# A wavelet channel mix on one core: eight early images, seven 2 MB places, a first spread without a pick, and a last pair that comes and goes by rows

**Trace summary.** One profiled execution on the slowest core, in us unless ns is written; L12 is line 12 of the kernel. 1 busy time (PEld: TensorE's weight loads), 2 busy tenths in 40 slices (PEclk: granted clock), 3 DMA queues, 4 the chain that ended last, 5 costly groups with the idle time before them and its releaser, 6 DMA issues.

```text
span 1986.0 us, 47541 instructions
## 1 busy us (share of the span) xinstructions
PE 1899.1 (96%) x19621; PEld 828.9 (42%) x19621; DVE 823.8 (41%) x931; ACT 484.0 (24%) x1055; POOL 73.2 (4%) x131
## 2 busy tenths in 40 slices
PE   8999999999999899999999999999999999999996
PEld 5666666666666564332232232232232232222221
DVE  2222222222222345555555555544444444444443
ACT  2233232332332451131121121121121121122110
POOL 1000000000000000000000000000000000000000
PEclk9999999999999999999999999999999999999998
DMA  9999999999999898999999999999999999999997
GB/s 377 408 415 422 420 421 422 421 422 422 421 422 422 321 403 339 417 423 429 431 432 428 430 432 431 430 432 431 430 432 432 430 431 432 429 429 426 426 424 318
DMA packets 79802, 827.13 MB, mean 416 GB/s; under 512 B 8864, under 2 KB 8864, under 8 KB 13216
## 3 DMA queue, kind: packets, MB, share of 16 engines
q1 hardware_dynamic: 62208, 573.00, 69.0%
q0 software_dynamic: 17568, 253.76, 30.2%
HBM read 558.29 MB, written 268.44 MB: 416 GB/s over the span
## 4 chain that ended last, share of the span: by engine, by line
PE 51%; DMA 42%; issue 2%; DVE 2%; SPq 2%; ACT 0%; POOLq 0%; ACTq 0%; DVEq 0%
PE ps L569 22%; DMA x_sb<-x 18%; DMA out<-x_sb 11%; PE ps L416 10%; DMA out<-work 9%; PE ps L546 6%; PE ps L429 4%; DMA work<-x 4%; PE ps L556 3%; PE ps L507 2%; PE ps L502 2%; SPq L333 1%; PE ps L440 1%; DVE x_sb L822 1%; PE ps L448 1%
## 5 line engine op out<-in xcount | busy, mean ns | idle before, releaser
L822 DVE TENSOR_TENSOR x_sb<-ps,x_sb 128x1024 f32<-128x1024 f32 x340 | 412.2, 1223 | 413.2 <-PE ps L569 224.8
L569 PE MATMUL ps<-work,const 128*64 128x512 f32 x1920 | 440.6, 601 | 17.2 <-DVE x_sb L822 11.2
L569 PE MATMUL ps<-spread_sb,const 128*64 128x512 f32 x1920 | 438.9, 599 | 16.1 <-DVE x_sb L822 9.3
L416 PE MATMUL ps<-x_sb,const 32*32 32x512 f32 x8192 | 286.3, 597 | 22.5 <-DMA x_sb<-x 19.6
L822 DVE TENSOR_TENSOR work<-ps,work 128x1024 f32<-128x1024 f32 x172 | 208.4, 1223 | 204.2 <-PE ps L569 108.1
L546 PE MATMUL ps<-const,pick 128*84 128x512 f32 x512 | 275.7, 621 | 1.0 <-issue 1.0
L429 PEld LDWEIGHTS ps<-const,work 128*128 128x128 f32 x2048 | 246.0, 192 | 52.1 <-ACT work L612 37.7
L569 PEld LDWEIGHTS ps<-work,const 128*64 128x64 f32 x1920 | 130.2, 139 | 318.9 <-issue 273.1
L569 PEld LDWEIGHTS ps<-spread_sb,const 128*64 128x64 f32 x1920 | 129.2, 138 | 317.7 <-issue 269.8
L429 PE MATMUL ps<-const,work 128*128 128x84 f32 x2048 | 255.0, 277 | 0.0
L612 ACT COPY work<-ps 128x512 f32<-128x512 f32 x256 | 131.4, 600 | 416.4 <-PE ps L416 416.4
(11 more groups left out here) (42 smaller groups left out, 525.5 us busy)
## 6 DMA issues: line engine op xcount, KB each, us to landing
x_sb<-x SPq DMA_DIRECT2D x256, 1024.0 KB, 10.1
x_sb<-x POOLq DMA_DIRECT2D x80, 2048.0 KB, 15.4
out<-x_sb SPq DMA_DIRECT2D x80, 2048.0 KB, 35.7
work<-x POOLq DMA_DIRECT2D x40, 2048.0 KB, 15.3
out<-work SPq DMA_DIRECT2D x40, 2048.0 KB, 35.9
work<-w_full SPq DMA_DIRECT2D x30, 896.0 KB, 6.7
out<-x_sb SPq DMA_DIRECT2D x10, 1024.0 KB, 8.2
work<-x SPq DMA_DIRECT2D x6, 1024.0 KB, 5.6
```

The source lines that it names most:

```text
L416: last = nc.tensor.matmul(ps[to:to + TILE, m], const[part, A3H + TILE * r:A3H + TILE * r + TILE], x_sb[part, GROUP * a + m, r], start=r == ...
L569: last = nc.tensor.matmul(ps[64 * h:64 * h + 64, 2 + k], const[:, SH + P * k + u:SH + P * k + P:2], spread(c - u + h), start=True, stop=True)
L822: nc.vector.tensor_tensor(part, ps[:, 2 + 2 * half:4 + 2 * half], part, ALU.add).then_inc(added[half], 1)
```

**Timings so far.**

| | us |
|---|---|
| time, median of 3 (lowest, highest) | 1988.36 (1987.88, 1989.85) |
| profiled execution: its own time | 1987.64 |
| profiled execution: span | 1986.0 |
| TensorE busy | 1899.1 (96%) |
| VectorE busy | 823.8 (41%) |
| ScalarE busy | 484.0 (24%) |

**Reference program.**

```python
yl, yh = dwt2(x, 4)             # x: 8 x 32 x 512 x 512 fp32, 12 taps, 4 levels, symmetric padding
yl = einsum('bixy,ioxy->boxy', yl, w_yl)                    # coarsest level: 42 x 42, mixed over channels
yh[-1] = einsum('bicxy,iocxy->bocxy', yh[-1], w_yh)         # its three high bands likewise
out = idwt2(yl, yh)             # the finer bands go through unchanged
```

**Change tried.**

- Eight early images in place of six. Images 6 and 7 of them lie over the last weight chunk and the diagonal blocks and are asked for when the last piece is mixed. The reloads of slots 6 and 7 go.
- Seven places in place of six: four in the slots, three in the work memory. The 120 pairs are 17 rounds of seven and one pair more.
- That last pair is loaded as two transfers of 1 MB, one per image, and stored as one of 1 MB and two of 0.5 MB.
- On the way to the first image, the first five sixths of the last step's coefficients are staged before the last piece is mixed, and the last sixth is staged straight from PSUM. The first spread reads `delta` directly, without a pick.
- The staging memory of later batches moves onto an early image's memory, with a wait of ScalarE for two early stores.
- TensorE's and ScalarE's last turn runs in the loop and so spreads two images that do not exist.

```diff
-EARLY = 6
-PLACES = 6
+EARLY = 8
+PLACES = 7
+ROUNDS2 = PAIRS // PLACES
...
-        place[3:3] = [work[:, e:e + 2 * IMAGE].rearrange("p (r w) -> p r w", w=SIZE) for e in (0, AT_W)]
+        place += [work[:, e:e + 2 * IMAGE].rearrange("p (r w) -> p r w", w=SIZE) for e in (0, AT_W, AT_W + 2 * IMAGE)]
...
-        stage = work[:, at:at + STEPS * Q * ROWS].rearrange("p (v r) -> p v r", v=STEPS)
+        stage = work[:, AT_EARLY:AT_EARLY + STEPS * Q * ROWS].rearrange("p (v r) -> p v r", v=STEPS)
...
-            for k in range(3):
+            for k in range(SLOTS // 2):
                 pool.wait_ge(x_stored[2 * k], 16)
                 pool.wait_ge(x_stored[2 * k + 1], 16)
                 load_pair(k, k)
-            refill(6)
-            refill(7)
-            for k, e in ((3, 0), (4, 3)):
+            for k, e in ((4, 0), (5, 3), (6, 5)):
                 pool.wait_ge(early_stored[e], 16)
                 pool.wait_ge(early_stored[e + 1], 16)
                 load_pair(k, k)
-            pool.wait_ge(x_stored[6], 32)
-            pool.wait_ge(x_stored[7], 32)
-            load_pair(5, 5)
-            with pool.Fori(1, PAIRS // PLACES) as i:
+            with pool.Fori(1, ROUNDS2) as i:
                 for k in range(PLACES):
                     pool.wait_ge(pair_stored[k], 16 * i)
                     load_pair(k, PLACES * i + k)
+            pool.wait_ge(pair_stored[0], 16 * ROUNDS2)
+            for u in range(2):
+                pool.dma_start(place[0][:, 4 * u:4 * u + 4], x_pairs[0, :, 4 * u:4 * u + 4]).then_inc(last_loaded[u], 16)
...
             for e in range(3, EARLY):
-                piece_mixed(PIECES - RING + e - 3)
-                piece_mixed(PIECES - RING + e - 2)
+                piece_mixed(min(PIECES - RING + e, PIECES + 1) - 3)
+                piece_mixed(min(PIECES - RING + e, PIECES + 1) - 2)
                 load_early(e)
...
+            sp.wait_ge(added[1], IMAGES)
+            sp.dma_start(out_pairs[0, :, 0:4], place[0][:, 0:4]).then_inc(last_stored, 16)
+            for half in range(2):
+                sp.wait_ge(added[half], IMAGES + 1)
+                rows = slice(4 + 2 * half, 6 + 2 * half)
+                sp.dma_start(out_pairs[0, :, rows], place[0][:, rows]).then_inc(last_stored, 16)
...
+            def first_spread():
+                pe.wait_ge(d_copied, STEPS + IDLE + 1)
+                nc.tensor.matmul(ps[0:ROWS, 0], delta[0:ROWS, CHANNELS - SLOTS], const[0:ROWS, SW:SW + SIZE],
+                                 start=True, stop=True).then_inc(s_done[0], 1)
...
-            with pe.Fori(TURNS - TURNS_BATCH, TURNS - 1) as t:
+            with pe.Fori(TURNS - TURNS_BATCH, TURNS) as t:
                 turn2(t)
-            turn2(TURNS - 1, last=True)
...
+            def copy_last_first():
+                n = U * (PARTS - 1)
+                act.wait_ge(mixed_copied, RING + PIECES - 1)
+                act.wait_ge(d_done, ROUNDS)
+                nc.scalar.copy(first_stage[:].rearrange("p (q r) -> p q r", q=Q)[:, :, 0:n],
+                               mix_sb[:, FULL, :, 0:n, BATCH - 1])
+            def copy_last_piece():
+                k, n = PIECES - 1, U * (PARTS - 1)
+                act.wait_ge(mixed[k % 2], k // 2 + 1)
+                (_, of), = sums_of(k)
+                nc.scalar.copy(first_stage[:].rearrange("p (q r) -> p q r", q=Q)[:, :, n:ROWS],
+                               of[:, :, :, BATCH - 1]).then_inc(first_staged, 1)
...
+                    if batch is not None and c == 0:
+                        act.wait_ge(early_stored[2], 16)
+                        act.wait_ge(early_stored[EARLY - 1], 16)
...
+            for u in range(2):
+                dve.wait_ge(last_loaded[u], 16)
+                add(IMAGES - 2 + u, place[0][:, 4 * u:4 * u + 4])
```

More of the change, by code:

```diff
@@ L54 @@
 IDLE = ROUNDS + 1 - STEPS
-EARLY = 6
-PLACES = 6
+EARLY = 8
+PLACES = 7
 PAIRS = IMAGES // 2 - SLOTS
+ROUNDS2 = PAIRS // PLACES
+assert PAIRS == PLACES * ROUNDS2 + 1
 WARM = 9
@@ L202, in wavelet_mix_kernel @@
         place = [x_sb[:, 2 * s:2 * s + 2].rearrange("p h r w -> p (h r) w") for s in range(SLOTS // 2)]
-        place[3:3] = [work[:, e:e + 2 * IMAGE].rearrange("p (r w) -> p r w", w=SIZE) for e in (0, AT_W)]
-        APART = -(-(AT_W + IMAGE * (EARLY - 3) - 2 * IMAGE) // ROWS)
+        place += [work[:, e:e + 2 * IMAGE].rearrange("p (r w) -> p r w", w=SIZE) for e in (0, AT_W, AT_W + 2 * IMAGE)]
+        APART = -(-(AT_W + 4 * IMAGE - 2 * IMAGE) // ROWS)
         at = 2 * IMAGE + (APART + CHANNELS) * ROWS
@@ L207, in wavelet_mix_kernel @@
         AT_SPREAD = AT_EARLY - 2 * SIZE
-        assert at + STEPS * Q * ROWS <= AT_SPREAD and AT_DIAG + 2 * 4 * U * QB <= AT_SPREAD
+        assert max(at, AT_W + IMAGE * (EARLY - 3), AT_DIAG + 2 * 4 * U * QB) <= AT_SPREAD
         more_spread = work[:, AT_SPREAD:AT_EARLY].rearrange("p (a w) -> p a w", a=2)
-        stage = work[:, at:at + STEPS * Q * ROWS].rearrange("p (v r) -> p v r", v=STEPS)
+        assert STEPS * Q * ROWS <= IMAGE
+        stage = work[:, AT_EARLY:AT_EARLY + STEPS * Q * ROWS].rearrange("p (v r) -> p v r", v=STEPS)
         ps = ctx.enter_context(nc.psum_tensor("ps", [P, 8, 512], F32))
@@ L250, in wavelet_mix_kernel @@
         x_loaded = sems("x_loaded", SLOTS)
-        reloaded = [None] * EARLY + sems("reloaded", SLOTS - EARLY)
         h_done = sems("h_done", HALVES)
@@ L281, in wavelet_mix_kernel @@
         pair_stored = sems("pair_stored", PLACES)
+        last_loaded = sems("last_loaded", 2)
+        last_stored = sem("last_stored")
         block = ctx.enter_context(nc.Block())
@@ L296, in load_pair @@
                 pool.dma_start(place[k], x_pairs[n * -1 + (PAIRS - 1)]).then_inc(pair_loaded[k], 16)
-            def refill(c):
-                pool.wait_ge(x_stored[c], 16)
-                pool.dma_start(x_sb[:, c], x_rows[IMAGES - 2 * SLOTS + c]).then_inc(reloaded[c], 16)
-            for k in range(3):
+            for k in range(SLOTS // 2):
                 pool.wait_ge(x_stored[2 * k], 16)
@@ L361, in _ @@
             for e in range(3, EARLY):
-                piece_mixed(PIECES - RING + e - 3)
-                piece_mixed(PIECES - RING + e - 2)
+                piece_mixed(min(PIECES - RING + e, PIECES + 1) - 3)
+                piece_mixed(min(PIECES - RING + e, PIECES + 1) - 2)
                 load_early(e)
-            def store(c, t):
-                sp.wait_ge(added[1], SLOTS * t + c + 2)
-                sp.dma_start(out_rows[IMAGES - SLOTS * (t + 1) + c], x_sb[:, c]).then_inc(x_stored[c], 16)
             for c in range(SLOTS):
-                store(c, 0)
+                sp.wait_ge(added[1], c + 2)
+                sp.dma_start(out_rows[IMAGES - SLOTS + c], x_sb[:, c]).then_inc(x_stored[c], 16)
             for c in range(EARLY):
@@ L376, in _ @@
                 sp.dma_start(out_rows[IMAGES - 2 * SLOTS + c], early[c]).then_inc(early_stored[c], 16)
-            for c in range(EARLY, SLOTS):
-                store(c, 1)
-            with sp.Fori(0, PAIRS // PLACES) as i:
+            with sp.Fori(0, ROUNDS2) as i:
                 for k in range(PLACES):
@@ L385, in _ @@
             for c in range(SLOTS):
-                sp.wait_ge(x_stored[c], 16 if c < EARLY else 32)
+                sp.wait_ge(x_stored[c], 16)
             for k in range(PLACES):
-                sp.wait_ge(pair_stored[k], 16 * (PAIRS // PLACES))
+                sp.wait_ge(pair_stored[k], 16 * ROUNDS2)
+            sp.wait_ge(last_stored, 48)
         @block.tensor
@@ L571, in pair_stage, with turn2 @@
                     last.then_inc(o_done[half], 1)
-            def turn2(t, last=False, batch=None):
+            def turn2(t, batch=None):
                 for c in range(SLOTS):
@@ L576, in turn2 @@
                         spread_stage(c + 2, t)
-                    elif not last:
+                    else:
                         spread_stage(c + 2 - SLOTS, t + 1)
@@ L584, in _ @@
             pe.wait_ge(cleared, 5)
-            spread_stage(0, 0)
+            first_spread()
             for c in range(2 * SLOTS):
@@ L688, in _ @@
                     build_high(k + 2)
+                if k == PIECES - 1:
+                    copy_last_piece()
                 copy_mixed(k)
+                if k == PIECES - 2:
+                    copy_last_first()
                 i, j = divmod(k, RING)
@@ L697, in _ @@
                 for at, v in TURNED.items():
-                    if k == last_piece(v):
+                    if k == last_piece(v) and v < FULL:
                         copy_first(v, at)
@@ L751, in _ @@
             act.wait_ge(d_copied, STEPS + IDLE + 1)
-            pick_image(0, 0)
+            act.sem_inc(picked[0], 1)
             pick_image(1, 0)
@@ L765, in _ @@
                 turn2(TURNS_BATCH * k + TURNS_BATCH - 1, batch=k + 1)
-            with act.Fori(TURNS - TURNS_BATCH, TURNS - 1) as t:
+            with act.Fori(TURNS - TURNS_BATCH, TURNS) as t:
                 turn2(t)
-            turn2(TURNS - 1, last=True)
```

(3 more changed lines are left out.)

**After the run.** About level: a run takes 0.35% less time than it did.

The changed kernel takes 1981.79 us (median of 8; 1978.97 to 1984.54), the kernel before 1988.12 us in the same session (median of 8; 1984.76 to 1991.50). The ratio is 0.9965, 95% interval 0.9955 to 0.9975: 7.0 us less, 5.0 to 8.9. The forecast was 1973.0 us with a range from 1966 to 1981.

The account below looks back on a forecast made before the run. From the end of the mixing on, the DMA engines were taken as the limit, at 429 GB/s. Terms 4.9 + 1.2 + 10 = 16 us, of which 15 counted, gave 1973 us, range 1966 to 1981.

Parts of the forecast that it names:

- the forecast tail: Behind the last load's landing: the 2 MB store starts only near 1972.7 us, alone, at 223 GB/s; about 10 us off.
- Early images into the hole behind the mixing: Stretches from 740 and 750 us: two more early images (2.1 MB) at 429 GB/s fit in, 4.9 us off.
- Shorter chain to the first image: Behind the last product: one short copy replaces copies of 0.54 and 0.80 us, the first pick goes; about 1.2 us off.
- Last two images by rows: At the end: storing by halves cuts 21.4 us behind the last landing to about 8.8; about 10 us off.
- Seventh place: In the load and store stream: one more place deepens the queue but adds no rate.
- the feared fall to 421: Strongest way to slower: seven places cut 429 to 421 GB/s over some 1,200 us, 23 us lost, 1996 us; slower 0.03.
- The rival that the seventh place took back 10 us of a good split: Rival for the split alone on the kernel before: split worth 10 us, lost to later stores; then 1978 us. No chance given.

**Why the prediction was wrong: the forecast tail was not waiting for the last store.**

The main cause: the change took 7.0 us off (5.0 to 8.9) where 15 were forecast. The filled hole behind the mixing, a stretch from 740 us in which the DMA engines had stood half idle, gave 4.9 of them; everything else together, timed with that hole left open, gave 1.4 (-0.8 to 3.4). Two thirds of the forecast stood on the tail, and there the end was not set by when the last store could start, but by one of the 16 DMA engines, which was some 20 us behind the other 15 and had work without a break to the end.

- **Early images into the hole behind the mixing: right, with its size.** Forecast: 2.1 MB at 429 GB/s, 4.9 us. With these two images loaded 34 us later and all else as changed, the kernel took 1986.67 us in place of 1981.79: 4.9 us. In the stretches from 740 and 750 us the rate rose from 188 and 251 to 398 and 315 GB/s. A hole in which all engines stand idle is one for the late engine too; that would explain why filling it counted in full. The gain shows late: up to 1928 us the last completions of the same stores come at most 1.1 us earlier than before, and 4.8 to 4.9 us earlier from 1961 us on, when no loads are left to issue. No run had the filled hole with six places (buffers of 2 MB), so whether it needs the seventh to hold what was loaded ahead is open.
- **Shorter chain to the first image: right in the trace, not seen in the time.** Forecast 1.2 us. From the end of the last product to the first spread it went from 3.06 us (737.81 to 740.87) to 1.68 us (738.97 to 740.65), 1.4 us less. The mixing ended 1.2 us later in the profiled execution, and no kernel with this part alone was timed.
- **Last two images by rows: the step that failed.** Forecast: 21.4 us behind the landing of the last load would become 8.8, for about 10 us net. They became 21.2 us (1959.9 to 1981.1). With the split put alone into the kernel before, the time fell by 3.0 us (1.2 to 5.0; 1.9 by the medians); with the split alone taken out of the changed kernel, it rose by 1.3 us by the medians, 2.0 by the ratios. So these runs put it at one to three microseconds (the interval reaches 5.0), not ten. In the traces it gave nothing: with the split or without, the late engine ended 4.8 or 4.9 us behind its part of the last store before that pair.
- **What was misread.** The stretch from 1976 to 1981 us, 223 GB/s at a busy share of 0.52, was taken as the rate of a lone store. Cut finer, it is a burst of up to 477 GB/s and then one packet of 16 KB after another, 27 GB/s, from one engine. The same trickle stood ahead of that store as well, while TensorE and VectorE finished the last image: an engine with a backlog was at work all through the supposed wait. Its parts of the last three stores ended at 1975.9, 1980.7 and 1985.5 us, 4.8 us apart, which is eight packets of 0.61 us each. Starting the last store earlier puts its bytes sooner into that engine's queue, and the queue ends when it did.
- **Where the backlog comes from.** Each store reports 16 completions, one for each engine. Of the stores issued from 1800 to 1900 us before the change, the 15th completion came after 14.4 us and the 16th after 36.2; from 900 to 1000 us they had come together, after 17.7 and 17.9. In between, the late engine finished a store every 9.87 us and the fifteenth every 9.64. A place is loaded again only when the last part of its store has landed, so the lag stops growing once all places wait for that engine. Whether it then slows the other 15 is not shown: the rate was 430 GB/s while all kept together, and 426 to 432 later.
- **Seventh place: right that it adds no rate.** From 900 to 1900 us the rate was 429 to 431 GB/s after the change, 426 to 432 before; the feared fall to 421 did not come. With it the late engine was 45.2 us behind a store's issue in place of 36.2. The rival that the seventh place took back 10 us of a good split falls with the split alone on six places: 3.0 us, not 10. It was not timed alone.
- **The range.** It ended at 1981, and 1981.79 was measured. A case in which the tail gives nothing, 1988 less 4.9 and 1.2, makes 1982 us; the range left it out, so its upper end counted on some of the tail in every case.

The Trainium skill, page DMA: Bandwidth & Descriptors, section Latency and other measured facts, states that engines 7 and 15 are usually slower than the rest in traces, and gives as a best guess, not a certain one, that the software queue's descriptor rings load their ports. The first half agrees with these traces as far as they go: one engine is late by some 20 us, and two were in the trace of the run that split the last stores, though the traces do not tell their numbers. The guess cannot be the whole reason here: with the loads of the second pass, from its second round of places on, moved to the hardware queue, the last completion still came after 19.6 us where the fifteenth came after 7.3. It may be part of it, as that lag of 12.3 us is less than the 20.8 of the changed kernel.

What stays open: which engine it is, and why it is late. Splitting stores into 120 and 8 partitions, to relieve the sixteenth engine, gave 1996.63 us for the last stores and 2043.09 us for one store in seven, with three late engines in place of one in the latter. In the trace of the former two engines were late, and a split store had three late completions where a whole one had two; by this count both late engines had a part in it, and the engine that was left out was not a late one in that execution.

**What to carry to other kernels.**

Before a tail is priced, cut its DMA rate into slices of half a microsecond. In this kernel a level of a sixteenth of the full rate meant that one engine was working off a backlog, and then neither an earlier nor a smaller last store moved the end by more than some 3 us. Compare the 15th with the 16th completion of a transfer in the middle of a long stream: a gap that grows until the buffers are full shows an engine that falls behind, and here one buffer more let it fall further back (45.2 us for 36.2). A gap in which all engines stand idle was the safe gain, and its price was the bytes put into it over the full rate. Where two executions differ by a few us, compare them store by store: a difference that stands there before the changed code runs does not come from it.

**What the runs showed of the hardware.**

- The DMA busy share was 1.01 from 900 to 1900 us both while all engines kept together and while one was 20 us behind: the mean over 16 engines does not show a late one.
- A DMA packet of 16 KB took 0.61 us in the median, in the full stream as in the tail where one engine worked alone. Sixteen engines at that pace make 429 GB/s, and the stream ran at 426 to 432.
- The late engine is not a matter of the software queue alone. With nearly all transfers of the second pass on the hardware queue one engine was still 12.3 us late, and the rate fell from 431 to about 400 GB/s in the last quarter; that this engine set the lower rate is not shown, as loads also queued behind stores there.
- Splitting a 128-partition store into 120 and 8 partitions was dear: doing it to one store in seven took the kernel from 1981.79 to 2043.09 us, 3.6 us for each split store, and whole stores beside it then had three late engines.
